# Single fp32 matmuls in place of three-pass split products, and LSTM inputs read in place, in a four-layer graph network

## What was changed

The function that made three passes makes one, of the first operands of its pairs. All split tiles are float32 instead of float32r, so that the "high" tile holds the full value and the matmul is a plain fp32 one. The low parts are still computed (they are now zero) and still waited for, but no product reads them. The two products of the attention that had two passes, over a high and a low tile, make one. The input products of the LSTM read the layer's states where they lie, with a step of 1 to 4 elements between columns, and the packed copies on ScalarE and GpSimd, with their item in the list and their semaphores, are gone. TensorE now waits for the states itself.

The diff, without the declarations whose type changes from F32R to F32:

```diff
@@ -11,7 +11,6 @@
 
 
 
-F32R = mybir.dt.float32r
 I32 = mybir.dt.int32
 
 P = 128
@@ -62,9 +61,7 @@
 
 def product(pe, out, lhs, rhs, start=True, stop=True):
 
-    pe.matmul(out, lhs[0], rhs[0], start=start, stop=False)
-    pe.matmul(out, lhs[0], rhs[1], start=False, stop=False)
-    return pe.matmul(out, lhs[1], rhs[0], start=False, stop=stop)
+    return pe.matmul(out, lhs[0], rhs[0], start=start, stop=stop)
 
 
 def keep_busy(pe, out, lhs, rhs, n):
...
@@ -679,7 +676,7 @@
 
         J, K = sh.J, sh.NE // P
         bn = take_over(nc, sh, later)
-        xh, xl, hh, hl = (LS[:, 2 * i:2 * i + 2, :] for i in range(4))
+        hh, hl = (LS[:, 2 * i:2 * i + 2, :] for i in (2, 3))
         ypair = ((yh[:, :, :], yl[:, :, :]), (LS[:, 0:BABY, :], LS[:, BABY:2 * BABY, :]))
         ych, ycl = yh, yl
         flat1 = B1[:, :, :, :].rearrange("p c b d -> p (c b d)")
@@ -701,8 +698,8 @@
         names = ("w_in", "g_in", "b_in", "ones_done", "set_mm", "set_free", "set_hi", "gbias_done", "wg_hi", "wg_done",
                  "xsh_done", "xsl_done", "ring_mm", "ring_hi", "ring_free", "xb_done", "th_done",
                  "tl_done", "n_own", "var1_done", "root1_done", "ln1_done", "var2_done",
-                 "root2_done", "x1_done", "relu_done", "h1l_done", "hq_done", "xs_done",
-                 "x_hi", "hs_done", "c_own", "c_own2", "c_done", "tanh_done", "h_done", 
+                 "root2_done", "x1_done", "relu_done", "h1l_done", "hq_done", 
+                 "hs_done", "c_own", "c_own2", "c_done", "tanh_done", "h_done", 
                  "rstd_done", "wh_spill", "wh_in",
                  "a_in", "bw_in", "aw_in", "p_in", "drow_in", "ss_in", "iota_done", "own_done", "ah_done", "ah_hi",
                  "ah_lo", "xz_hi", "xz_lo", "x2_done",
@@ -858,7 +855,7 @@
             rest = rest[rest.index(giant("t", 0, 1)) + 1:]
             parts += rest
             assert sum(item[0] == "set" for item in flat(parts)) == NSET
-            return flat(parts) + [("H", 0, 0)]
+            return flat(parts)
 
         WORK = {"xt": 43, "y": 68, "b": 156, "t": 272, "s": 272, "c": 68, "r": 43, "at": 43, "wt": 43, "a": 68, "w": 68}
 
@@ -910,7 +907,6 @@
                     at_ = to_
                 goal += FILL[p_, t_ == 0] * scale_
                 before = [("C", q_, k_ - 1)] if k_ else [("C", q_ - 1, NS - 1)] if q_ else []
-                before += [("H", q_, k_ + 1)] if k_ < NS - 1 else [("H", q_ + 1, 0)] if q_ < NQ - 1 else []
                 first_, second_ = halves
                 cut_ = next((i + 1 for i, item in enumerate(first_) if item[0] in EVACUATED or item[-1] == C - 1), 0)
                 extra = {1: [("r", q_ - 1, 0)], 2: [("r", q_ - 1, 1)], 3: [("r", q_ - 1, 2), ("st2", q_ - 1, 0)],
@@ -1231,12 +1227,18 @@
                     pe.wait_ge(S["set_free"], NSET)
                 if k == first_step(p_):
                     wait(pe, wi_in[slot], 16 * (2 * q + (p_ > 2)))
-                pe.wait_ge(S["xs_done"], NS * q + k + 1)
+                hv = view(p_, t, s, q)[0]
+                if p_ == 1:
+                    pe.wait_ge(S["hq_done"], QB * q + s + 1)
+                elif t == 0:
+
+                    last = max(i for i in range(k) if steps[i][0] == p_ - 1
+                               and (steps[i][2] == s if p_ > 2 else steps[i][2] // 2 == s))
+                    pe.wait_ge(S["h_done"], HF * q + hf_before(last) + 1)
                 for gate in gates_of(t):
                     per = NF if gate == F else NS
                     wait(pe, gate_act[gate], per * q + uses(k, gate))
-                    ins = product(pe, sh.psum[:, gate, 0:n], (WI[:, slot, 0, gate, :], WI[:, slot, 1, gate, :]),
-                                  (xh[:, s % 2, 0:n], xl[:, s % 2, 0:n]), stop=(t == 0))
+                    ins = pe.matmul(like(sh.psum[:, gate, :], p_, n), WI[:, slot, 0, gate, :], hv, start=True, stop=(t == 0))
                     if t == 0:
                         ins.then_inc(gate_mm[gate], 1)
 
@@ -1337,20 +1339,6 @@
             def conv_relu(q, b):
                 act.wait_ge(S["ring_free"], ring["v", q, b, 0] + 1)
                 act.activation(h1h[:, b % 2, :, :], us[b % 2], ACT.Relu).then_inc(S["relu_done"], 1)
-
-            def split_h(q, k):
-
-                p_, t, s = steps[k]
-                hv, n = view(p_, t, s, q)
-                if p_ == 1:
-                    act.wait_ge(S["hq_done"], QB * q + s + 1)
-                elif t == 0:
-
-                    last = max(i for i in range(k) if steps[i][0] == p_ - 1
-                               and (steps[i][2] == s if p_ > 2 else steps[i][2] // 2 == s))
-                    act.wait_ge(S["h_done"], HF * q + hf_before(last) + 1)
-                wait(act, gate_mm[O], NS * q + k - 1)
-                act.activation(like(xh[:, s % 2, :], p_, n), hv, ACT.Copy).then_inc(S["x_hi"], 1)
 
             def lstm(q, k):
                 p_, t, s = steps[k]
@@ -1442,8 +1430,6 @@
                     aggregate_high(at[0])
                 elif kind == "w":
                     widened_out(*at)
-                elif kind == "H":
-                    split_h(*at)
                 elif kind == "L":
                     lstm(*at)
                 elif kind == "C":
@@ -1817,14 +1803,6 @@
                 pool.iota(bn["iota"][:, :], pattern=[[1, N]], base=0, channel_multiplier=0)\
                     .then_inc(S["iota_done"], 1)
 
-            def split_h(q, k):
-
-                p_, t, s = steps[k]
-                hv, n = view(p_, t, s, q)
-                pool.wait_ge(S["x_hi"], NS * q + k + 1)
-                low_part(pool, like(xl[:, s % 2, :], p_, n), hv, like(xh[:, s % 2, :], p_, n))\
-                    .then_inc(S["xs_done"], 1)
-
             def degree_roots():
                 pool.wait_ge(S["deg_done"], 1)
                 pool.tensor_tensor(sh.dinv[:, :], deg[:, :], sh.const[:, sh.ROOT, 0:C], ALU.pow)\
@@ -2235,9 +2211,8 @@
                 begin_act(("G", n))
                 for c in range(C):
                     cols = slice(c * D, (c + 1) * D)
-                    for part in (XH, XL):
-                        ins = pe.matmul(act_bank(("G", n)), part[:, n % 2, cols], GZ[:, c, :, :],
-                                        start=(c == 0 and part is XH), stop=(c == C - 1 and part is XL))
+                    ins = pe.matmul(act_bank(("G", n)), XH[:, n % 2, cols], GZ[:, c, :, :],
+                                    start=(c == 0), stop=(c == C - 1))
                 ins.then_inc(S["pe_act"], 1)
 
             def project_edges(n):
@@ -2280,9 +2255,8 @@
                 pe.wait_ge(S["va_lo"], n + 1)
                 begin_act(("S", n))
                 for k in range(K):
-                    for part in (vah, val):
-                        ins = pe.matmul(act_bank(("S", n)), part[:, n % QB, k, :], GsT[:, k, :],
-                                        start=(k == 0 and part is vah), stop=(k == K - 1 and part is val))
+                    ins = pe.matmul(act_bank(("S", n)), vah[:, n % QB, k, :], GsT[:, k, :],
+                                    start=(k == 0), stop=(k == K - 1))
                 ins.then_inc(S["pe_act"], 1)
 
             def project(n):
...
```

One pair of the declarations, for example:

```diff
-        AT = (sb("ATh", [P, C, N], F32R), sb("ATl", [P, C, N], F32R))
+        AT = (sb("ATh", [P, C, N], F32), sb("ATl", [P, C, N], F32))
```

More of the change, by code:

```diff
@@ L118, in phase_operators @@
         L = sb("L", [P, C, N])
-        Lh = sb("Lh", [P, C, N], F32R)
-        Ll = sb("Ll", [P, C, N], F32R)
+        Lh = sb("Lh", [P, C, N], F32)
+        Ll = sb("Ll", [P, C, N], F32)
         RP = sb("RP", [P, NCO, D])
@@ L128, in phase_operators @@
         turned = sb("turned", [P, C, W])
-        U = sb("U", [P, C, W], F32R)
+        U = sb("U", [P, C, W], F32)
         UT = sb("UT", [W, NG, N])
@@ L603, in take_over @@
     masks = at[0]
-    sh.GZ = room("GZ", [P, C, 2, NE], F32R)
+    sh.GZ = room("GZ", [P, C, 2, NE], F32)
     weights = at[0]
-    sh.GsT = room("GsT", [P, NE // P, N], F32R)
+    sh.GsT = room("GsT", [P, NE // P, N], F32)
     sh.aWT = room("aWT", [P, 3, P])
     sh.kept = at[0]
-    sh.WT = (room("WTh", [P, J, P], F32R), room("WTl", [P, J, P], F32R))
+    sh.WT = (room("WTh", [P, J, P], F32), room("WTl", [P, J, P], F32))
     sh.W2T = room("W2T", [P, J, P])
@@ L616, in take_over @@
     for part in "hl":
-        bn["AhT" + part] = room("AhT" + part, [P, C, N], F32R)
-        bn["XZ" + part] = room("XZ" + part, [P, 2, C, D], F32R)
+        bn["AhT" + part] = room("AhT" + part, [P, C, N], F32)
+        bn["XZ" + part] = room("XZ" + part, [P, 2, C, D], F32)
         bn["turned" + part] = room("turned" + part, [P, N], offset=at[0] - 4 * N)
@@ L621, in take_over @@
     for part in "hl":
-        bn["GH" + part] = room("GH" + part, [P, 2, N], F32R)
+        bn["GH" + part] = room("GH" + part, [P, 2, N], F32)
     bn["iota"] = room("iota", [P, N], I32)
@@ L644, in phase_main @@
         sb, sem = allocators(nc, ctx)
-        AT = (sb("ATh", [P, C, N], F32R), sb("ATl", [P, C, N], F32R))
```

(35 more changed lines are left out.)

## What the kernel has to compute

```python
# layer 0: eight times
ax = jnp.einsum('nm,bmd->bnd', adj_mx, h)
f = alph * 0.5 * (ax - h) + h @ w_eff - h + x0
h = h + dt * f
# layer 1
h = relu(einsum('ts,bsh->bth', adj, x @ Wg0 + bg0))
h = relu(einsum('ts,bsh->bth', adj, h @ Wg1 + bg1))
for p in range(1, 5):                       # windows of p nodes
    nw = Tv // p
    wins = h[:, :nw * p, :].reshape(Bv * nw, p, Hd)
    last = lstm_last(Wih[p - 1], Whh[p - 1], bih[p - 1], bhh[p - 1], wins)
    h = h.at[:, jnp.arange(nw) * p + (p - 1), :].set(last.reshape(Bv, nw, Hd))
# layer 2
agg = einsum('nm,bmd->bnd', A_hat, features)
h = relu(batchnorm(agg @ W1.T + b1)); out = batchnorm(h @ W2.T + b2)
# layer 3
e = einsum('behd,hd->beh', leaky_relu(Xq[:, src] + Xq[:, dst]), a) + log(A0[src, dst] + EPS)
attn = segment_softmax(e, src)
Y = segment_sum(attn[..., None] * Xv[:, dst], src) @ W_out.T
```

## Where the time went without the edit

| | before |
|---|---|
| time, median of 3 (lowest to highest) | 995.52 us (994.5 to 995.93) |
| span of the profiled execution | 994.9 us |
| PE busy | 933.1 us (94%), 5202 matmuls |
| PE weight loads busy | 801.6 us (81%) |
| VectorE busy | 664.6 us (67%) |
| ScalarE busy | 546.2 us (55%) |
| GpSimd busy | 311.3 us (31%) |
| granted TensorE clock, mean | 0.983 |

### One profiled run, no edit

How to read it: one execution, slowest core, us unless ns; L and a number is a source line. 1 busy time by engine, 2 the same in 40 slices (tenths; PEclk the granted TensorE clock), 3 DMA queues, 4 the chain that set the end, 5 groups by cost and what they waited for, 6 DMA issues and landing times. The chain is left out here.

```text
span 994.9 us, 14572 instructions
## 1 busy us (share of the span) xinstructions
PE 933.1 (94%) x5202; PEld 801.6 (81%) x5202; DVE 664.6 (67%) x1628; ACT 546.2 (55%) x1136; POOL 311.3 (31%) x289
## 2 busy tenths in 40 slices
PE   7999998999999999999999999899989999978993
PEld 5689987899998898998889899788778974556773
DVE  7665444445647657665755775598887877788867
ACT  2042314764636565554656564557677648475667
POOL 3011222331233234223323333224333230155663
PEclk9999999999999999999999999999999999999998
DMA  8040011001010100101010010301010000000014
GB/s 227 2 82 22 2 43 64 22 22 43 1 44 1 43 22 1 43 2 43 1 43 22 3 42 1 125 1 56 14 39 22 1 1 1 0 1 1 1 43 127
DMA packets 33994, 31.62 MB, mean 32 GB/s; under 512 B 8450, under 2 KB 28034, under 8 KB 33924
## 3 DMA queue, kind: packets, MB, share of 16 engines
q1 hardware_dynamic: 32900, 30.64, 10.0%
q10 hardware_dynamic: 960, 0.07, 0.1%
q0 software_dynamic: 64, 0.00, 0.0%
HBM read 22.83 MB, written 7.87 MB: 31 GB/s over the span
## 5 line engine op out<-in xcount | busy, mean ns | idle before, releaser
L1368 ACT ACTIVATE gates<-psum,gbias 128x256 f32<-128x256 f32 (+2 forms) x312 | 159.2, 565 | 70.5 <-PE psum L67 66.1
L65 PE MATMUL psum<-LS,WI 128*128 128x256 f32 (+2 forms) x312 | 104.1, 334 | 8.8 <-ACT gates L1368 6.2
L78 POOL TENSOR_TENSOR LS<-A,LS 128x512 fp32r<-128x512 f32 (+2 forms) x44 | 48.6, 1105 | 177.5 <-ACT LS L1353 177.4
L67 PE MATMUL psum<-LS,WI 128*128 128x256 f32 (+2 forms) x312 | 102.9, 330 | 0.0
L66 PE MATMUL psum<-LS,WI 128*128 128x256 f32 (+2 forms) x312 | 102.9, 330 | 0.0
L78 POOL TENSOR_TENSOR LS<-Hodd,LS 128x512 fp32r<-128x512 f32 (+2 forms) x44 | 48.3, 1097 | 153.2 <-ACT LS L1353 153.2
L78 DVE TENSOR_TENSOR yl<-psum,yh 128x512 fp32r<-128x512 f32 x58 | 39.6, 689 | 65.5 <-ACT yh L1310 43.9
L78 POOL TENSOR_TENSOR XSl<-X,XSh 128x512 fp32r<-128x512 f32 x32 | 43.0, 1344 | 107.0 <-ACT XSh L1305 107.0
L65 PE MATMUL psum<-B2h,LT2h 128*128 128x256 f32 x256 | 72.7, 284 | 1.0 <-DVE X L1481 1.0
L65 PEld LDWEIGHTS psum<-LS,WI 128*128 128x128 f32 x312 | 59.2, 190 | 17.4 <-POOL LS L78 10.2
L67 PE MATMUL psum<-B2h,LT2l 128*128 128x256 f32 x256 | 72.4, 283 | 0.0
(11 more groups left out here) (379 smaller groups left out, 2699.8 us busy)
## 6 DMA issues: line engine op xcount, KB each, us to landing
WI<-lstm_weights SPq DMA_DIRECT2D x14, 512.0 KB, 3.6
WH<-lstm_weights SPq DMA_DIRECT2D x11, 512.0 KB, 4.6
X<-in_x SPq DMA_DIRECT2D x16, 256.0 KB
out<-X SPq DMA_DIRECT2D x16, 256.0 KB, 2.3
lstm_weights<-WI SPq DMA_DIRECT2D x4, 512.0 KB, 3.2
lstm_weights<-WH SPq DMA_DIRECT2D x3, 512.0 KB, 2.7
A<-in_adj SPq DMA_DIRECT2D x4, 256.0 KB, 4.4
z_A<-in_adj SPq DMA_DIRECT2D x1, 1024.0 KB, 5.3
```

Source lines behind the costliest of these rows:

```text
L65: pe.matmul(out, lhs[0], rhs[0], start=start, stop=False)
L67: return pe.matmul(out, lhs[1], rhs[0], start=False, stop=stop)
L78: return eng.tensor_tensor(out, full, high.bitcast(F32), ALU.subtract)
L1368: act.activation(gates[:, gate, 0:n], sh.psum[:, gate, 0:n], ACT.Tanh if gate == G else ACT.Sigmoid, bias=gbias[:, p_ - 1, gate:gate + 1]) ...
```

## Timing with the edit

Change in run time: +30.2%.

The change makes the kernel slower by nearly a third: 1296.21 us (median of 4, 1293.69 to 1296.6) against 995.72 us before, timed in the same rounds. The ratio is 1.3018, with a 95% interval of 1.2984 to 1.3051.

What follows compares the result with a forecast made beforehand. The prediction took TensorE to bound the kernel where the change acts. Savings of 150 + 37 + 8 = 195 us were to bring 995.5 to about 800 us, between 760 and 860.

Steps and rivals of the forecast that it cites:

- The price of a plain fp32 matmul: Late batch norm's twelve matmuls: 0.43 us each at 512 columns, 0.22 at 256, against 0.68 and 0.35 for three passes.
- the 260 us less work for TensorE: Products of 512, 256 and between, nearly all before 830 us: 135 + 61 + 65 us of TensorE time saved.
- the strongest way to end slower: Input products of windows three and four: 208 strided matmuls each about 1 us longer, about 1010 us; slower 0.02.
- the gain of 195 us: Whole kernel: 150 us from 170 to 790 us, 37 from 60 to 170, 8 before 60 and after 790.
- That TensorE bounds the kernel: From 60 to 790 us: TensorE busy about 707 of 730 us, VectorE 463, ScalarE 403.
- That the copies' removal wins: Ahead of the LSTM's input products: state splits on ScalarE and GpSimd go for good, the GpSimd half 1.1 us each.
- VectorE's own splits run shorter with GpSimd's gone: Splits of the layer's states: without the GpSimd half, VectorE's own may run shorter; no size given.
- What would follow from a shorter product: From 170 to 790 us: TensorE needs about 390 us, VectorE about 410; about 470 us expected instead of 620.
- a lower one was feared: Whole kernel: a lower granted clock on a less busy TensorE would take back some gain; no size given.

## Afterwards

### Why the prediction was wrong

- **The price of a plain fp32 matmul was read as half of what it is.** This is the step that failed, and the 260 us less work for TensorE with which the forecast began rested on it. The prediction took the twelve records of the late batch norm (5.42 us together) for twelve matmuls and got 0.43 us each at 512 columns. They are six. The trace of the kernel before showed it: that group has 64 records, and its loop issues 16 batches x 2 matmuls = 32. A plain fp32 matmul stands in the trace as two weight loads and two matmul records, each at 0.84 ns a column, against 0.45 for an fp32r pass. So it costs 0.858 us at 512 columns and 0.432 at 256, where three fp32r passes cost 0.684 and 0.360. The change replaced each product by one that is 20 to 25% dearer, not 37% cheaper.
- **What that is worth.** By the measured distances the term "about 260 us less" is 167 us more: 536 x 0.174 + 472 x 0.072 + 192 x 0.126 + 152 x 0.104, for the products of 512, 256, 384 and 340 columns. The attention's two-pass products, which the prediction did not price, cost (64 + 32) x (0.858 - 0.462) = 38 us more of TensorE. 44 matmuls that only keep TensorE busy and 32 of the operators' vectors, whose tiles turned from fp32r to fp32, cost another 28 and 20 us. The sum is 253 us; with the inputs of the LSTM still packed, TensorE's busy time rose by 246.
- **Main cause of the slower kernel, shown: the single fp32 matmuls.** With them alone, the inputs of the LSTM still packed, the kernel took 1214.4 us against 995.3: 219 of the 300 us.
- **Second cause, shown: the steps of three and four in the LSTM's input products.** Reading every third or fourth state puts 0.451 us between one record and the next whether it has 340 or 256 columns; side by side they take 0.286 and 0.216 us. That is 176 records x 0.165 + 240 x 0.235 = 85 us, and 2 us more at step 2. With as many columns read at step 1 instead the kernel went from 1296.2 to 1213.6 us, 83 us less; and with single fp32 input products that read in place put into the kernel before, all other products left at three passes, it took 1098.1 us against 995.3. Of that, 36 us are the price of a single fp32 matmul at step 1, the rest the steps. The prediction named this as the strongest way to end slower and wanted about 1 us for each of 208 matmuls to get there; they cost 0.33 us (step 3) and 0.47 us (step 4) each. The direction was right, but these 85 us alone would not have undone the gain of 195 us that was forecast.
- **That TensorE bounds the kernel: right, and that is why the loss shows nearly in full.** 333 us more of TensorE's work gave 300 us of time; the rest went into gaps.
- **That the copies' removal wins: not seen.** With the copies, and contiguous reads, the kernel took 1214.4 us, without them 1213.6. TensorE was busy 97% of both, so this does not tell what the removal would win with shorter products. It was right that VectorE's own splits run shorter with GpSimd's gone. VectorE's low part of the state takes 931 ns on average in the kernel with the copies and 660 in the one without, both with single fp32 matmuls and contiguous reads:

```profile
L76 DVE TENSOR_TENSOR LS<-gates,LS 128x256 f32<-128x256 f32 (+2 forms) x48 | 44.7, 931 | 1.6
```

```profile
L75 DVE TENSOR_TENSOR LS<-gates,LS 128x256 f32<-128x256 f32 (+2 forms) x48 | 31.7, 660 | 1.6
```

  The mean hides two cases. With the copies, 14 of the 16 splits of 340 columns had a GpSimd instruction beside them and took 1239 ns on average, the other 2 took 512; without the copies 3 had one (1483 ns) and 13 had none (512 ns). VectorE is not the bound, so this does not reach the end.
- **What would follow from a shorter product: too hopeful.** With each product cut to two passes, 0.46 us at 512 columns and so close to the assumed 0.43, the kernel took 870.4 us, not 800. TensorE then waits 126 us, and its granted clock falls to 0.944. So 236 us less work gave 125 us of time, 53%, where the forecast had 195 for 260, 75%. The run took 24 us less off TensorE than was forecast and kept the copies of the LSTM's inputs, for which TensorE waited 11.8 us, so it doesn't show on which side of 860 us, the end of the range, the assumed price would have come out.
- **The clock: a lower one was feared, a higher one came.** TensorE became busier and was granted 0.994 against 0.983. The fear was sound for a TensorE with less to do: 0.944 in the two-pass kernel.

The Trainium skill, "FP8 and Floating Point Precision", section "TensorE Precision Notes", says that true fp32 takes four passes through the array, and fp32 of reduced precision reads the value truncated. The trace fits: 0.858 us is 2060 cycles of 2.4 GHz for 512 columns, 4.0 a column, where an fp32r pass of 0.228 us has 1.07. How the four passes lie in the two records no run shows. An fp32r pass has one record in the trace, so four passes by that page against three of one record each would have forecast the sign.

The Trainium skill, "SBUF — State Buffer", section "Door 1: The DMA port swizzle", says in a note that lines are of 16 bytes and fp32 can be strided for free up to 4 elements. The runs differ: step 2 costs 5%, step 3 58% and step 4 109% over contiguous columns. The measurement decides here. The same note asks for at least two reads in a line for the full rate, and that fits better: step 2 is the last that has two in 16 bytes.

### What to carry to other kernels

Count records against the source before taking a duration from the trace: a group with twice as many matmul records as the loops issue is plain fp32, and each of its matmuls costs two of them. On a kernel that TensorE bounds, three fp32r passes over split operands are cheaper (0.68 us at 512 columns) than one fp32 matmul (0.86 us), and a packed copy on an engine with room is cheaper than a moving operand read at a step of three or four (1214.4 us against 1296.2). In the kernels compared here the engines that make the splits and the copies were busy 67% at most; what holds where they bound, no run shows.

### What the runs showed of the hardware

- In plain fp32 the time of a record goes with the step of the moving operand from two on: 0.88, 1.33 and 1.76 ns a column at steps 2, 3 and 4 (0.44 ns for each element of the step), and 0.84 ns at step 1. What a step costs in fp32r no run shows.
- In these runs a less busy TensorE was granted a lower mean clock: 0.944 at 86% busy, 0.983 at 94%, 0.986 at 96%, 0.994 at 98%.
- A split on VectorE is slower with a GpSimd instruction beside it: at 340 columns 512 ns without and 1239 ns with one on average, in the same trace (packed inputs, single fp32 matmuls). In the mean over all 48 splits of the LSTM's state this is 931 ns with GpSimd's 88 low parts of the LSTM inputs there, 660 with them gone.
